# Repeating loads at the head, the first statistics between maximum and index, and a PSUM copy moved from VectorE to ScalarE

## Chip, cores and metric

One core of a Trainium2 chip runs the whole program. The metric is the device time of one execution, in microseconds; several executions are measured and their median is given. The engines are TensorE (PE in the profile; PEld is its weight load), VectorE (DVE), ScalarE (ACT), GpSimd (POOL) and SyncE (SP), which here only issues transfers. An engine's queue of instructions carries a small q (ACTq, SPq) where it issues a transfer.

## What is computed

x has 512 x 512 tokens of 128 channels, in float32. Two layers follow each other. Only the first matters for the change:

```python
xn = ln(x)
a = sigmoid((xn @ Wa1 + ba1) * (xn @ Wa2 + ba2))     # 16 channels
b = sigmoid((xn @ Wb1 + bb1) * (xn @ Wb2 + bb2))     # 16 channels
g = sigmoid(xn @ Wg + bg)                            # 128 channels
z = einsum('bikc,bkjc->bijc', a, b)
x = x + g * (ln(z) * ln2_g + ln2_b) @ Wz + bz
```

The second layer normalises each token again, computes 64 logits per token (one per expert), and per expert keeps those with the highest softmax weight; they are pooled, run through a small network of that expert, and added back to their tokens. Of it the change touches the place where the 8 highest logits of a group and their positions are found.

## The kernel before

The tokens are worked in groups of 8 columns by 128 rows (a tile of 128 partitions x 8 x 128 values, 512 KB); there are 256 groups. The work has a head, two loops over the groups, and a tail for the chosen tokens. Every engine has its own program, written out by hand; they meet through semaphores. An engine executes its program in order, so a wait holds everything that is written behind it.

**The head (lines 389 to 401, 642 to 647, 775 to 795, 1295 to 1305).** SP issues 14 loads of weights and biases, the last of them bz (L401), and then goes straight on to the loads of x (L410). ScalarE's queue issues 24 loads: eight times Wz into 16 partitions each, and eight times the columns ln2_g and ln2_b (L643 to L645), so that each of the 8 token slots of a group has its copy. VectorE and TensorE wait until all weights have landed (L775, L1295, the count WEIGHT_DMAS), fold them together (VectorE's first instruction is L777), and then start the first loop.

**The first loop (body1 of each engine)** runs over chunks of 16 groups; u is the group within its chunk. Per group VectorE takes bn_stats of 8 token rows (L868), a chain of small instructions for the reciprocal root of the variance (for two groups at a time, in the even group; its last steps are L813 and L841), the product of the projections (L863) and one of the eight normalisations (L912); GpSimd does the other seven (L524). TensorE transposes the normalised tokens (L1324) and projects them (L1327). ScalarE moves what TensorE makes out of PSUM: the gate's sigmoid (L664), the projections (L668), the transposed tokens (L673), and writes sigmoid(product) of a and b into b_flat (L681). L668 waits until VectorE's product of two groups earlier has read its buffer.

In groups 4 to 11 of a chunk TensorE also transposes the a of the chunk before, in four quarters of 4 channels (L1342), into PSUM banks 6 and 7 in turn. VectorE copies each quarter into the buffer at_out (L924), at its own u of 10, 12, 14 and 0; SP stores it to aT_dram (L420 to L423), at its own u of 13, 15, 1 and 3, behind the load of x of the same u. There is one at_out, so a copy waits for the store of the quarter before; TensorE waits for a copy before it writes that bank again (L1339).

**Between the loops** aT_dram is read back, and z of the first slab of 256 columns is made.

**The second loop (body2 of each engine)** runs over the same 256 groups. Per group n VectorE multiplies the two halves of h in PSUM with the gate (L1015, L1023), finds the 8 largest logits of group n - 4 (L1031, the maximum) and their positions (L1035, the index: the engine runs it as a value load and a search), every second group scales the logits of group n - 3 (L1044; ScalarE does the others, L729), and takes bn_stats of the new y (L1050), between which stands the chain of small instructions for the root (L818 to L823, L800 to L813; the chain of two groups in the even one). GpSimd adds x to the gated values in two halves (L590, which raises y_low, and L592, which raises y_ready), and, at u of 1 in each four, sums z and its square (L548, L551), at u of 3 prepares the next normalised z (L568, L572). The first four bn_stats wait for y_low. ScalarE takes the exponential of the logits of group n - 4 in place (L745), after the index is done (cand_done); TensorE writes the next transposed logits over them (L1400) after exp_done.

The order on VectorE at this place:

```python
V.max(out=cand[:, b, s, 0:K], in_=psum[:, 6, :]).then_inc(max_done, 1)
...
V.max_index(out=place[:, b, s], in_max=cand[:, b, s, 0:K], in_values=psum[:, 6, :]).then_inc(cand_done, 1)
...
    dve.wait_ge(y_low, n + 1)
...
stats(0)
chain(2)
```

Of the kernel before, what the change touches and what calls it, by code (L numbers as in the profile page):

```python
# [52 lines left out]
def build(nc, x, Wa1, ba1, Wa2, ba2, Wb1, bb1, Wb2, bb2, ln2_g, ln2_b, Wg, bg, Wz, bz,  # L53
# [32 lines left out]
    with ctx:  # L86
# [300 lines left out]
        WEIGHT_DMAS = 5 + 4 + 1 + 2 + 1 + 1 + 3 * GT  # L387
# [251 lines left out]
        def _(act):  # L639
            A = nc.scalar  # L640

            for j in range(GT):
                act.dma_start(wz_raw[j * C:(j + 1) * C, :], Wz).then_inc(weights_in, 16)  # L643
                act.dma_start(ln2_col[j * C:(j + 1) * C, 0:1], ln2_g.unsqueeze(1)).then_inc(weights_in, 16)
                act.dma_start(ln2_col[j * C:(j + 1) * C, 1:2], ln2_b.unsqueeze(1)).then_inc(weights_in, 16)  # L645
# [4 lines left out]
            def body1(r):  # L650
                for u in range(U1):
                    n = r * U1 + u
                    for half in range(2):
# [16 lines left out]
                        if valid(n):  # L670
                            act.wait_ge(xt_psum, 2 * n + half + 1)
                            since(act, proj_ready, 2 * (n - 1) + half + 1)
                            A.activation(xT1[:, half], psum[:, half, :], ACT.Copy, bias=1.0).then_inc(xt_ready, 1)  # L673
                    m, v = n - 3, (u - 3) % U1
# [97 lines left out]
        def _(dve):  # L772
# [70 lines left out]
            def body1(r):  # L843
                for u in range(U1):
# [73 lines left out]
                    rm, w = chunk_of(r, u, 5), (u - 5) % U1  # L918
                    if w in (5, 7, 9, 11) and valid(rm - 1, NCHUNK):
                        q = (w - 5) // 2  # L920
                        dve.wait_ge(at_psum, 4 * (rm - 1) + q + 1 + 16)
                        since(dve, aT_stored, (4 * (rm - 1) + q) * 16)
                        dve.sem_inc(dve_gate, 1)
                        V.tensor_copy(at_out, psum[:, 6 + q % 2, :].rearrange("p (c i) -> p c i", i=P)  # L924
                                      ).then_inc(at_out_ready, 1)
# [58 lines left out]
            def body2(r, h, rr):  # L984
                for u in range(U2):
# [40 lines left out]
                    if valid(m):  # L1026
# [4 lines left out]
                        V.max(out=cand[:, b, s, 0:K], in_=psum[:, 6, :]).then_inc(max_done, 1)  # L1031
                    if valid(m):
# [13 lines left out]
                    bn = valid(n)  # L1046

                    def stats(t):
                        if bn:
                            last = V.bn_stats(st2[:, u // 2 % 2, u % 2 * GT + t], yg[:, u % NX, t])  # L1050
                            if t == GT - 1:
                                last.then_inc(ybn_done, 1)

                    if bn:
                        dve.wait_ge(y_low, n + 1)
# [4 lines left out]
                    stats(0)  # L1060
# [453 lines left out]
```

## Time and profile before

| what | value |
|---|---|
| median of 3 runs | 2855.85 us (2851.41 to 2858.16) |
| the profiled execution, device time | 2850.01 us |
| its span in the profile | 2848.3 us |
| first loop | about 26 to 1060 us of the span |
| second loop | about 1155 to 2710 us of the span |
| VectorE busy | 2471.4 us, 87% of the span |
| TensorE busy | 2449.9 us, 86% |
| GpSimd busy | 1836.3 us, 64% |
| ScalarE busy | 1572.0 us, 55% |
| DMA traffic | 763.53 MB, 268 GB/s over the span |

The profile is of one execution. Each engine's busy time is a union of its instructions' spans. An instruction's span can begin a little before the one ahead of it on the same engine ends, because they overlap in the pipeline; so the distance from one start to the next, and not the span, is what an instruction takes of its queue. A wait is put down to what ended it.

### The profile page before, as it was taken

To read this page: it belongs to the slowest core of one execution; us is meant where nothing else is said; L and a number is where in the kernel's file an instruction comes from. 1 tells how busy PE (TensorE), PEld (TensorE's weight loads), DVE (VectorE), ACT (ScalarE), POOL (GpSimd) and SP (SyncE) were. 2 spreads that over 40 slices of the span, in tenths; PEclk is the share of its full clock that TensorE was granted. 3 is DMA by queue.
4 is the path that set the end of the run, shared out by engine and by line. 5 is a ranking of instruction groups with operands and counts; after the bars stand their busy time and mean duration, and the time that the engine had idled before them with its cause. 6 is when DMAs were issued, how large, how long until landed. Compare 5 with 4: busy or idle time off the path is not lost. (4 is left out here: it accounts for less than half of the span.)

```text
span 2848.3 us, 74950 instructions
## 1 busy us (share of the span) xinstructions
PE 2449.9 (86%) x16595; PEld 2031.7 (71%) x16595; DVE 2471.4 (87%) x9763; ACT 1572.0 (55%) x4032; POOL 1836.3 (64%) x2714
## 2 busy tenths in 40 slices
PE   5999999999999995898998888889998989988816
PEld 4888888888888883677776676667776767766614
DVE  6999999999999981799999889899998999999941
ACT  3877777777777771354554444455544445545410
POOL 4888888888888782565666555566655656655530
PEclk9999999999999998999999999999999999999957
DMA  5988888888888874788887787778888888889916
GB/s 168 278 283 269 285 279 276 277 270 265 281 278 274 273 251 131 245 295 275 292 289 272 268 276 271 274 268 287 292 271 274 283 269 290 288 301 369 361 34 241
DMA packets 276377, 763.53 MB, mean 268 GB/s; under 512 B 45594, under 2 KB 78812, under 8 KB 275932
## 3 DMA queue, kind: packets, MB, share of 16 engines
q1 hardware_dynamic: 246988, 740.20, 77.2%
q10 hardware_dynamic: 28560, 19.35, 2.3%
q8 instruction: 104, 1.70, 0.2%
q14 instruction: 213, 1.74, 0.2%
q0 software_dynamic: 512, 0.53, 0.1%
HBM read 472.00 MB, written 287.97 MB: 267 GB/s over the span
## 5 line engine op out<-in xcount | busy, mean ns | idle before, releaser
L524 POOL TENSOR_SCALAR arena<-arena 128x128 f32<-128x128 f32 x1792 | 858.3, 493 | 203.1 <-DVE arena L841 203.1
L1327 PE MATMUL psum<-w_all,arena 128*128 128x192 f32 x4096 | 911.3, 328 | 0.1
L590 POOL TENSOR_TENSOR arena<-arena 128x512 f32<-128x512 f32 x256 | 326.3, 1275 | 569.4 <-DVE arena L1015 376.5
L1327 PEld LDWEIGHTS psum<-w_all,arena 128*128 128x128 f32 x4096 | 631.3, 194 | 39.5 <-ACT arena L673 0.4
L1324 PE MATMUL psum<-ident,arena 128*128 128x128 f32 x2048 | 570.0, 279 | 80.2 <-POOL arena L524 47.9
L736 ACT ACTIVATE arena<-psum 128x1024 f32<-128x1024 f32 x256 | 267.1, 1043 | 475.7 <-PE psum L1408 466.2
L1050 DVE BATCH_NORM_STATS2 arena<-arena 128x6 f32<-128x128 f32 x2048 | 502.7, 281 | 7.4 <-POOL arena L590 5.0
L868 DVE BATCH_NORM_STATS2 arena<-arena 128x6 f32<-128x128 f32 x2048 | 506.3, 279 | 0.4 <-issue 0.3
L1408 PE MATMUL psum<-w_exp,arena 128*128 128x64 f32 x4096 | 489.7, 273 | 0.0
L1408 PEld LDWEIGHTS psum<-w_exp,arena 128*128 128x128 f32 x4096 | 482.3, 193 | 0.0
L1369 PE MATMUL psum<-arena 64*128 64x512 f32 x1024 | 299.3, 662 | 142.8 <-DVE arena L1023 140.7
L664 ACT ACTIVATE arena<-psum 128x512 f32<-128x512 f32 x512 | 306.6, 599 | 159.4 <-PE psum L1327 143.8
L1324 PEld LDWEIGHTS psum<-ident,arena 128*128 128x128 f32 x2048 | 288.5, 141 | 134.4 <-POOL arena L524 74.9
L1393 PEld LDWEIGHTS psum<-ident,arena 128*128 128x128 f32 x2048 | 238.5, 145 | 131.6 <-POOL arena L590 39.1
L592 POOL TENSOR_TENSOR arena<-arena 128x512 f32<-128x512 f32 x256 | 324.4, 1267 | 0.0
L1393 PE MATMUL psum<-ident,arena 128*128 128x128 f32 x2048 | 296.5, 284 | 31.7 <-ACT arena L736 16.0
L673 ACT ACTIVATE arena<-psum 128x512 f32<-128x512 f32 x512 | 309.2, 604 | 10.2 <-PE psum L1324 10.2
L1356 PEld LDWEIGHTS psum<-b_flat,arena 128*128 128x128 f32 x1024 | 194.1, 200 | 147.9 <-issue 109.3
L1356 PE MATMUL psum<-b_flat,arena 128*128 (+1 forms) x1024 | 269.1, 409 | 32.5 <-DMA arena<-aT_dram 28.3
L729 ACT ACTIVATE arena<-psum,arena 128x64 f32<-128x64 f32 x1024 | 223.0, 328 | 65.9 <-PE psum L1400 21.9
L745 ACT ACTIVATE psum<-psum,arena 128x512 f32<-128x512 f32 x256 | 169.5, 662 | 131.0 <-DVE arena L1035 121.5
L668 ACT ACTIVATE arena<-psum 128x256 f32<-128x256 f32 x512 | 197.4, 386 | 79.6 <-DVE arena L863 69.3
(187 smaller groups left out, 3250.7 us busy)
## 6 DMA issues: line engine op xcount, KB each, us to landing
arena<-in_x_dram SPq DMA_DIRECT2D x512, 512.0 KB, 5.2
gate_dram<-arena SPq DMA_DIRECT2D x256, 512.0 KB, 5.7
arena<-gate_dram SPq DMA_DIRECT2D x256, 512.0 KB, 5.8
out_dram<-arena SPq DMA_DIRECT2D x256, 512.0 KB, 3.3
arena<-aT_dram SPq DMA_DIRECT2D x128, 256.0 KB, 5.5
aT_dram<-arena SPq DMA_DIRECT2D x64, 256.0 KB, 2.5
b_flat<-in_L_ffn_weight_dram ACTq DMA_DIRECT2D x64, 256.0 KB, 6.3
b_flat<-in_L_ffn_weight_dram SPq DMA_DIRECT2D x32, 512.0 KB, 11.4
```

What stands on the lines that cost most here:

```text
L524: norm = G.tensor_scalar(x_in[:, s, t], x_in[:, s, t], norm1[:, par, 0, i + t:i + t + 1], norm1[:, par, 1, i + t:i + t + 1], ALU.mult, ALU ...
L590: G.tensor_tensor(yg[:, s, 0:HT], yg[:, s, 0:HT], xg[:, s, 0:HT], ALU.add).then_inc(y_low, 1)
L592: G.tensor_tensor(yg[:, s, HT:GT], yg[:, s, HT:GT], xg[:, s, HT:GT], ALU.add).then_inc(y_ready, 1)
L664: A.activation(g_out[:, v % 4, half * HT:(half + 1) * HT].rearrange("p (b t) c -> p b t c", b=2), banks[:, :, :, 4 * C:], ACT.Sigmoid).the ...
L673: A.activation(xT1[:, half], psum[:, half, :], ACT.Copy, bias=1.0).then_inc(xt_ready, 1)
L868: last = V.bn_stats(st1[:, u // 2 % 2, u % 2 * GT + t], x_in[:, u % NX1, t])
L1050: last = V.bn_stats(st2[:, u // 2 % 2, u % 2 * GT + t], yg[:, u % NX, t])
L1324: xt = PE.transpose(psum[:, half, t * P:(t + 1) * P], x_in[:, u % NX1, half * HT + t], ident[:, :])
L1327: pr = PE.matmul(psum[:, 2 + 2 * half + t // 2, at:at + 4 * C + CZ], xT1[:, half, t * P:(t + 1) * P], w_all[:, :], start=True, stop=True)
L1356: last = PE.matmul(psum[:, bank, 0:SLAB], at_in[:, slot, k], ba_all[:, k, c, z_cols(slab)], start=(k == 0), stop=(k == KB - 1))
L1393: last = PE.transpose(psum[:, 2 + t // HT, t % HT * P:(t % HT + 1) * P], yg[:, v % NX, t], ident[:, :])
L1408: last = PE.matmul(psum[:, 4 + v % 2, t * E:(t + 1) * E], yT[:, t * P:(t + 1) * P], w_exp[:, :], start=True, stop=True)
```

## The change

Three edits. At the head the 24 loads of ScalarE's queue become three, each with a source that repeats 8 times; the count of weight loads becomes 5 + 4 + 1 + 2 + 1 + 1 + 3. In the first loop the copy of the transposed a into at_out goes from VectorE (lag 5) to ScalarE (lag 1): it stands at ScalarE's u of 6, 8, 10 and 12, behind the copy of the transposed tokens and ahead of the sigmoid of a and b. In the second loop the wait for y_low and the first bn_stats of a group move from behind the logits to between the maximum and the index.

```diff
@@ @@
-        WEIGHT_DMAS = 5 + 4 + 1 + 2 + 1 + 1 + 3 * GT
+        WEIGHT_DMAS = 5 + 4 + 1 + 2 + 1 + 1 + 3
@@ @@
-            for j in range(GT):
-                act.dma_start(wz_raw[j * C:(j + 1) * C, :], Wz).then_inc(weights_in, 16)
-                act.dma_start(ln2_col[j * C:(j + 1) * C, 0:1], ln2_g.unsqueeze(1)).then_inc(weights_in, 16)
-                act.dma_start(ln2_col[j * C:(j + 1) * C, 1:2], ln2_b.unsqueeze(1)).then_inc(weights_in, 16)
+            act.dma_start(wz_raw, Wz.unsqueeze(0).to_broadcast([GT, C, CZ])).then_inc(weights_in, 16)
+            act.dma_start(ln2_col[:, 0:1], ln2_g.unsqueeze(1).unsqueeze(0).to_broadcast([GT, C, 1])).then_inc(weights_in, 16)
+            act.dma_start(ln2_col[:, 1:2], ln2_b.unsqueeze(1).unsqueeze(0).to_broadcast([GT, C, 1])).then_inc(weights_in, 16)
@@ @@
                             A.activation(xT1[:, half], psum[:, half, :], ACT.Copy, bias=1.0).then_inc(xt_ready, 1)
+                    rm, w = chunk_of(r, u, 1), (u - 1) % U1
+                    if w in (5, 7, 9, 11) and valid(rm - 1, NCHUNK):
+                        q = (w - 5) // 2
+                        act.wait_ge(at_psum, 4 * (rm - 1) + q + 1 + 16)
+                        since(act, aT_stored, (4 * (rm - 1) + q) * 16)
+                        act.sem_inc(act_gate, 1)
+                        A.activation(at_out, psum[:, 6 + q % 2, :].rearrange("p (c i) -> p c i", i=P), ACT.Copy
+                                     ).then_inc(at_out_ready, 1)
                     m, v = n - 3, (u - 3) % U1
@@ @@
-                    rm, w = chunk_of(r, u, 5), (u - 5) % U1
-                    if w in (5, 7, 9, 11) and valid(rm - 1, NCHUNK):
-                        q = (w - 5) // 2
-                        dve.wait_ge(at_psum, 4 * (rm - 1) + q + 1 + 16)
-                        since(dve, aT_stored, (4 * (rm - 1) + q) * 16)
-                        dve.sem_inc(dve_gate, 1)
-                        V.tensor_copy(at_out, psum[:, 6 + q % 2, :].rearrange("p (c i) -> p c i", i=P)
-                                      ).then_inc(at_out_ready, 1)
@@ @@
                         V.max(out=cand[:, b, s, 0:K], in_=psum[:, 6, :]).then_inc(max_done, 1)
+                    bn = valid(n)
+
+                    def stats(t):
...
+                    if bn:
+                        dve.wait_ge(y_low, n + 1)
+                    stats(0)
                     if valid(m):
                         dve.wait_ge(max_done, m + 1)
                         dve.sem_inc(dve_gate, 1)
@@ @@
-                    if bn:
-                        dve.wait_ge(y_low, n + 1)
                     if u == 2:
                         finish(0)
                     if u == 3:
                         finish(6)
-                    stats(0)
                     chain(2)
```

## Rows read from the trace of the kernel before

**Rows 1.** the page's head: the span of the profiled execution

```profile
span 2848.3 us, 74950 instructions
```

**Rows 2.** busy time by stretch: start:end, length, each engine's busy us, granted clock, DMA, GB/s

```profile
142.00:1000.00 858.00, 795.29 (x5276) 716.84 (x5274) 802.03 (x3642) 651.28 (x1478) 708.30 (x1480) 1.00 0.85 276
...
1200.00:2600.00 1400.00, 1247.92 (x8390) 984.51 (x8388) 1305.29 (x4652) 688.42 (x1990) 842.14 (x781) 0.98 0.83 283
```

**Rows 3.** timeline of the head: start us, length us, engine, line, operation

```profile
6.57 0.43 SPq L401 DMA_DIRECT2D arena<-in_L_conv_bz_dram  x1
...
12.30 0.54 ACTq L645 DMA_DIRECT2D arena<-in_L_conv_ln_b_dram  x1
18.62 0.29 DVE L777 TENSOR_SCALAR arena<-arena 128x128 f32<-128x128 f32 x1 [18.62 <-DMA arena<-in_L_conv_ln_b_dram]
```

**Rows 4.** transfers issued in 0 to 40 us: line, count, size, us to landing

```profile
w_z_dram<-arena ACTq DMA_DIRECT2D x1, 256.0 KB, 2.1
```

**Rows 5.** groups by line, 142 to 1000 us: busy us, mean ns; idle us, releaser

```profile
L673 ACT ACTIVATE arena<-psum 128x512 f32<-128x512 f32 x423 | 255.5, 604 | 0.0
...
L668 ACT ACTIVATE arena<-psum 128x256 f32<-128x256 f32 x422 | 162.9, 386 | 73.4 <-DVE arena L863 64.0
...
L924 DVE COPY arena<-psum 128x512 f32<-128x512 f32 x53 | 36.7, 692 | 7.3 <-issue 2.3
```

**Rows 6.** timeline of VectorE around one copy, 510.5 to 512.3 us

```profile
510.85 0.16 DVE L813 SCALAR_TENSOR_TENSOR arena<-arena 128x16 f32<-128x16 f32 x1
511.15 0.69 DVE L924 COPY arena<-psum 128x512 f32<-128x512 f32 x1
511.76 0.16 DVE L841 SCALAR_TENSOR_TENSOR arena<-arena 128x16 f32<-128x16 f32 x1
```

**Rows 7.** timeline of ScalarE, the same stretch

```profile
511.04 0.43 ACT L681 ACTIVATE b_flat<-arena 128x256 f32 x1
511.92 0.60 ACT L664 ACTIVATE arena<-psum 128x512 f32<-128x512 f32 x1 [0.45 <-PE psum L1327]
```

**Rows 8.** groups by line, VectorE, 1200 to 2600 us

```profile
L822 DVE SCALAR_TENSOR_TENSOR arena<-arena 128x16 f32<-128x16 f32 x115 | 51.2, 445 | 0.0
...
L1035 DVE MATCH_VALUE_LOAD arena<-arena,psum 128x8 f32 x229 | 21.1, 92 | 38.7 <-issue 5.6
```

**Rows 9.** timeline of an even group behind the sums of z

```profile
1805.15 0.68 DVE L1031 MAX8 arena<-psum 128x8 f32<-128x512 f32 x1
1805.19 1.27 POOL L590 TENSOR_TENSOR arena<-arena 128x512 f32<-128x512 f32 x1
...
1805.98 0.09 DVE L1035 MATCH_VALUE_LOAD arena<-arena,psum 128x8 f32 x1
...
1806.41 1.27 POOL L592 TENSOR_TENSOR arena<-arena 128x512 f32<-128x512 f32 x1
1806.67 0.28 DVE L1050 BATCH_NORM_STATS2 arena<-arena 128x6 f32<-128x128 f32 x1
1806.86 0.85 DVE L822 SCALAR_TENSOR_TENSOR arena<-arena 128x16 f32<-128x16 f32 x1
```

**Rows 10.** timeline of an odd group; the last row is from TensorE's own timeline

```profile
1811.68 1.27 POOL L590 TENSOR_TENSOR arena<-arena 128x512 f32<-128x512 f32 x1 [4.00 <-DVE arena L1015]
1812.10 0.69 DVE L1031 MAX8 arena<-psum 128x8 f32<-128x512 f32 x1
...
1812.94 0.09 DVE L1035 MATCH_VALUE_LOAD arena<-arena,psum 128x8 f32 x1
...
1813.82 0.66 ACT L745 ACTIVATE psum<-psum,arena 128x512 f32<-128x512 f32 x1 [0.79 <-DVE arena L1035]
...
1814.74 0.63 PE L1400 MATMUL psum<-ident,arena 128*128 128x128 f32 x4
```

**Rows 11.** timelines of GpSimd and VectorE in the other kind of even group

```profile
1816.71 1.32 POOL L590 TENSOR_TENSOR arena<-arena 128x512 f32<-128x512 f32 x1
...
1817.41 0.68 DVE L1031 MAX8 arena<-psum 128x8 f32<-128x512 f32 x1
```

More of the change, by code:

```diff
@@ L1031, in body2 @@
                         V.max(out=cand[:, b, s, 0:K], in_=psum[:, 6, :]).then_inc(max_done, 1)
+                    bn = valid(n)
+                    def stats(t):
+                        if bn:
+                            last = V.bn_stats(st2[:, u // 2 % 2, u % 2 * GT + t], yg[:, u % NX, t])
+                            if t == GT - 1:
+                                last.then_inc(ybn_done, 1)
+                    if bn:
+                        dve.wait_ge(y_low, n + 1)
+                    stats(0)
                     if valid(m):
@@ L1045, in body2 @@
                                         root.unsqueeze(2).to_broadcast([P, GT, E]), ALU.mult).then_inc(logit_ready, 1)
-                    bn = valid(n)
-                    def stats(t):
-                        if bn:
[L1050 to L1054, printed above, removed]
-                        dve.wait_ge(y_low, n + 1)
                     if u == 2:
```

## The prediction

> **What bounds the kernel now.** I read the span first [rows 1] and then the busy time by stretches [rows 2]. The first loop over the groups (the stretch 142 to 1000) has VectorE busy 802 of 858 us and TensorE 795; ScalarE has 651, GpSimd 708, the DMA engines 0.85. The second loop (1200 to 2600) has VectorE busy 1305 of 1400 us, TensorE 1248, GpSimd 842, ScalarE 688. So VectorE is the fullest engine in both, TensorE a close second in the first. The groups of instructions by line tell which of the two leads: ScalarE's copy of the projections, L668, idles 73 us, of which 64 us are put down to VectorE's product L863 [rows 5]. ScalarE feeds TensorE there, so TensorE is paced by VectorE, and a microsecond taken off VectorE's queue is a microsecond of that loop as long as TensorE has the room: 62.7 of 858 us, 7%. The head is a chain of its own: VectorE's first instruction starts at 18.62 us, released by a load of ln_b [rows 3].
>
> **The head.** Eight copies each of Wz, ln2_g and ln2_b are issued one by one from ScalarE's queue, the last at 12.30, 0.54 us for its issue [rows 3]. With three repeating loads that queue is done by about 2.5 us. What is late next is SP's own queue: its last weight, bz, is issued at 6.57 [rows 3], just ahead of the first x. How long bz takes to land the trace does not say. The lower end is w_z, issued with nothing beside it, which lands in 2.1 us [rows 4]: 8.7 us, a gain of 9.9. The far end is the ln_b load itself, issued at 12.30 among the x loads and landed by 18.62, 6.3 us: 12.9, a gain of 5.7. Bz has nothing ahead of it but small loads and the x loads come behind it in its queue, so it is nearest to the first; I take 9.4. The number of 4-byte pieces stays the same (8 x 16 become 128). Everything behind the first VectorE instruction then moves up together; the first x loads wait for no weight.
>
> **The copy of the transposed a.** Removed from VectorE: 64 copies of 128x512 at 692 ns, with 7.3 us of idle time ahead of 53 of them [rows 5]. Its place in the queue shows what one takes: L813 starts at 510.85, the copy at 511.15, L841 at 511.76 [rows 6]. The 0.30 between L813 and the copy stays, because L841 needs L813's result as well; the 0.61 from the copy to L841 goes. Of the 64, the four of the last chunk stand behind the last group, where each waits for the store before it, and save nothing. So 60 x 0.60 = 36 us. The upper end is (36.7 + 7.3) / 53 = 0.83 each, 50 us; the lower end is nothing, if something else holds the loop (rivals).
>
> Added to ScalarE: 64 copies of the same shape. The same engine makes the same kind of copy, L673, in 604 ns [rows 5]. Where it is put, before L681, ScalarE is idle 0.45 us ahead of the next L664, waiting for TensorE's L1327 [rows 7]; instructions of ScalarE overlap a little, so a 604 ns copy takes 0.5 to 0.6 us of its queue. It fits to within 0.05 to 0.15 us, under TensorE's matmuls, and I cost it at nothing; without that cover it is 60 x 0.5 = 30 us. It waits for at_psum (TensorE made that quarter one group earlier) and for the store of the quarter before, two groups earlier; queued behind it are L681 and the next L664. Who waits for it: SP, whose aT store stands ahead of the next x load, and TensorE at the quarter after next. L681 starts at 511.04 and VectorE's copy at 511.15 [rows 6, 7], so the copy is made at the same moment as before, and SP's queue behind it keeps its order and time.
>
> **The first statistics ahead of the index.** Today VectorE idles between maximum and index for the maximum's own result: 38.7 us before the value load of 229 groups [rows 8], 0.17 each, 43 us for 256. The change puts the first bn_stats (0.19 of the queue, from its start at 1806.67 to the next at 1806.86 [rows 9]) into that gap, but with it the wait for y_low, GpSimd's L590; queued behind that wait are the index, the logits and everything else on VectorE, and ScalarE's exponential waits for the index.
>
> In an odd group the maximum runs 1812.10 to 1812.79 and L590 ends at 1812.95 [rows 10]. The statistics start at about 1812.98, the index at 1813.18 instead of 1812.94: 0.24 later, less the 0.2 that is taken out further down, 0.04 lost. In an even group behind GpSimd's sums of z the maximum ends at 1805.83, but L590 only at 1806.46 [rows 9]: the index would start at 1806.69 instead of 1805.98, 0.71 later, 0.51 net. But what follows is not free to start: the small L822 starts at 1806.86 and takes 0.85, until GpSimd's L592 ends at 1807.68 [rows 9]. Over the loop L822 has a mean of 445 ns [rows 8], where the like L841 takes 0.16 us [rows 6]. The late index ends at about 1807.4, still inside L592, so L822 ends where it ended before: loss zero. In the other even groups L590 ends (1818.03) as the maximum ends (1818.09) [rows 11]; the index keeps its time, L822 arrives 0.18 earlier, waits for L592 and ends at the old time: gain zero. The 0.04 of the odd groups goes the same way, since GpSimd's row of work from the odd L590 to the even L592 sets the even group's time. I take 0, with 12 us either way: 12 us won if L822 of the other 64 even groups moved up freely by 0.18, 5 us lost by 126 x 0.04, and some room.
>
> The Trainium skill's page "SBUF — State Buffer", section "Who interferes with whom", says that a VectorE instruction with two SBUF inputs and a GpSimd instruction that reads SBUF exclude each other, the later one blocking fully until the first is done. By it the even groups win nothing and the sum below stays; were L822's 0.85 us chance, it would be 12 us better. The trace agrees with the page in where L822 ends.
>
> **The sum.** -9.4 - 36 + 0 = -45.4 us. The profiled execution took 2850.0 (a span of 2848.3 and 1.7 around it) and would take 2804.6; it lies 0.2% below the median of the three runs, 2855.85. Against the median: 2810.5.
>
> **The rivals.** (1) Phase two wins too: if GpSimd's spans end later in the profile than y_low is really raised, and L822 is not held by L592, each of 252 groups saves 0.15 us, 38 us: 2773. For it speaks that GpSimd's spans are rough; against it L822's length. (2) ScalarE's copy pushes TensorE: the 0.45 us gap [rows 7] is just too small, and TensorE then waits for L664's and L673's buffers. All 30 us of cover would come back: 2840. For it speaks that TensorE is at 93% already; against it that L668's 64 us of waiting for VectorE [rows 5] shrink by the same change. (3) The change doesn't do what it says: the copies are off the path, because transfers at 0.85 hold the first loop; only the head is won: 2846. Against it stands L668's wait. (4) Slower: in the second loop the whole delay of the index is handed on. Its place is the odd group's exponential: it runs 1813.82 to 1814.48, and TensorE's transposes of the next logits, which overwrite its bank, start at 1814.74 [rows 10]; a delay of 0.24 eats that margin, and 0.71 in a quarter of the groups goes beyond it. Price: 126 x 0.24 + 63 x 0.71 = 75 us, in all +30: 2885. It decides from 45.4 / 252 = 0.18 us per group. Against it stands that TensorE has slack before it next waits for VectorE.
>
> **How the numbers follow.** Forecast 0.59, with a range of its own from 2796 (copies at their upper end) to 2828 (head 5.7; copies 0.45 each, with the overrun of 0.15 on ScalarE, 27; 5 lost in the second loop); rival 1 0.15, rival 2 0.12, rival 3 0.06, rival 4 0.08. The range from 2772 to 2840 takes in the forecast and rivals 1 and 2 and leaves out 0.14. Within 0.2% (5.7 us, about what a measurement of this kernel can tell from no change) lies only a mixture, rival 3 with less from the head: 0.05. Slower: 0.08. Faster: 0.87.
>
> **What would show it.** In the changed kernel's profile: VectorE's first instruction near 9 us; no COPY in VectorE's first loop, a ScalarE copy of about 600 ns ahead of the sigmoid of a and b, and the distance from one group to the next 0.6 us shorter on VectorE at the four copies of each chunk; L664 still released by L1327 and not the other way round. In the second loop: the idle time before the value load near zero, a wait for L590 before the first statistics in its place, L822 longer than 445 ns on average, and the time from one L1015 to the one two groups later unchanged. Wrong would be: a TensorE idle behind L673 in the first loop (rival 2), or a second loop that is shorter (1) or longer (4) by more than 12 us.

## The result, and the profile after

The changed kernel takes 2845.7 us (median of 6 runs, 2840.15 to 2847.86) against 2855.55 for the kernel before on the same chip: a ratio of 0.9962, 95% interval 0.9952 to 0.9973. It is 9.85 us faster. The forecast was 45.4 us, and the range ended at 2840. Of the three terms the head came (9.9 us), the order of the statistics cost nothing, and the copies, forecast at 36 us, gave nothing that shows in the time.

The span of the profiled execution after (2845.97 us of device time), to be read against [rows 1]:

```profile
span 2844.3 us, 74908 instructions
```

The head of after as a timeline, which answers to [rows 3]. Bz is issued at 7.18, has landed by 8.68, and releases VectorE's first instruction (now L784) 9.9 us earlier than before:

```profile
2.75 0.60 ACTq L644 DMA_DIRECT2D arena<-in_L_conv_ln_b_dram  x1
...
7.18 0.43 SPq L401 DMA_DIRECT2D arena<-in_L_conv_bz_dram  x1
...
8.68 0.28 DVE L784 TENSOR_SCALAR arena<-arena 128x128 f32<-128x128 f32 x1 [8.68 <-DMA arena<-in_L_conv_bz_dram]
```

Busy time by stretches of after; the first two rows answer to [rows 2], the columns are the same:

```profile
142.00:1000.00 858.00, 807.03 (x5281) 726.12 (x5280) 779.51 (x3593) 673.01 (x1532) 704.87 (x1479) 0.98 0.86 277
1200.00:2600.00 1400.00, 1272.60 (x8380) 993.33 (x8379) 1279.61 (x4648) 689.88 (x1991) 839.04 (x777) 0.96 0.83 284
200.00:900.00 700.00, 658.45 (x4304) 592.69 (x4305) 637.10 (x2937) 549.89 (x1251) 574.46 (x1204) 0.98 0.85 275
```

And the stretch 200 to 900 of the kernel before, for the third row:

```profile
200.00:900.00 700.00, 648.93 (x4304) 585.09 (x4303) 653.51 (x2969) 531.27 (x1205) 577.49 (x1206) 1.00 0.86 277
```

This pair holds the whole question. In 700 us VectorE is busy 16.4 us less, and TensorE has made the same 4304 matmuls: the work taken off VectorE has in this pair turned into idle time of VectorE. TensorE for its part is busy 9.5 us longer for the same matmuls, at a mean granted clock of 0.98 instead of 1.00.

Groups by line of after, 142 to 1000 us, which answer to [rows 5] (L667 was L668, L672 was L673; L679 is the new copy):

```profile
L672 ACT ACTIVATE arena<-psum 128x512 f32<-128x512 f32 x423 | 254.8, 602 | 0.0
L663 ACT ACTIVATE arena<-psum 128x512 f32<-128x512 f32 x423 | 253.3, 599 | 115.9 <-PE psum L1326 108.9 <-DMA gate_dram<-arena 2.2
L667 ACT ACTIVATE arena<-psum 128x256 f32<-128x256 f32 x422 | 162.5, 385 | 69.1 <-DVE arena L870 63.5
...
L679 ACT ACTIVATE arena<-psum 128x512 f32<-128x512 f32 x52 | 32.7, 629 | 0.0
L825 DVE TENSOR_TENSOR arena<-arena 128x16 f32<-128x16 f32 x105 | 23.1, 220 | 28.7 <-issue 17.0 <-POOL arena L524 11.5
```

The copy has moved and costs ScalarE 629 ns without any idle time of its own. But L667 still waits 63.5 us for VectorE's product (64.0 before), and in the last row a new idle time stands: 28.7 us of VectorE ahead of L825, the first instruction of the chain of small ones, 17.0 of it put down to "issue". In the kernel before the same place (L818) had 5.5 us of "issue" and 7.2 of L524 in the waits of VectorE. TensorE, too, waits differently: longer behind ScalarE's L672 (L673 before), which the prediction had named as a sign that it was wrong. From its waits, 142 to 1000 us (total us, times, longest), before and after:

```profile
PE psum L1324 <- POOL arena L524: 33.2, 62, 0.9
PE psum L1324 <- ACT arena L673: 23.6, 16, 2.6
```

```profile
PE psum L1323 <- ACT arena L672: 39.1, 31, 2.9
...
PE psum L1323 <- POOL arena L524: 4.0, 13, 0.4
```

So the next thing to look at is when L825 waits.

### The profile page after: what moved, and what is told of

The parts are those of the page before. It is cut to its first block and busy times, and to the rows that moved or that the text cites. A ratio compares the mean times of both kernels' runs of the same rounds, so it can differ in the third digit from the quotient of the medians.

```text
span 2844.3 us, 74908 instructions
## 1 busy us (share of the span) xinstructions
PE 2492.0 (88%) x16595; PEld 2052.9 (72%) x16595; DVE 2419.6 (85%) x9699; ACT 1600.7 (56%) x4096; POOL 1833.7 (64%) x2714
## 5 line engine op out<-in xcount | busy, mean ns | idle before, releaser
L524 POOL TENSOR_SCALAR arena<-arena 128x128 f32<-128x128 f32 x1792 | 855.4, 492 | 194.2 <-DVE arena L848 194.2
L1326 PE MATMUL psum<-w_all,arena 128*128 128x192 f32 x4096 | 921.8, 330 | 0.1
L590 POOL TENSOR_TENSOR arena<-arena 128x512 f32<-128x512 f32 x256 | 326.1, 1274 | 571.0 <-DVE arena L1014 381.4
L1326 PEld LDWEIGHTS psum<-w_all,arena 128*128 128x128 f32 x4096 | 636.8, 196 | 40.8 <-ACT arena L672 0.3
L1035 DVE BATCH_NORM_STATS2 arena<-arena 128x6 f32<-128x128 f32 x2048 | 518.3, 283 | 67.7 <-POOL arena L590 65.2
L875 DVE BATCH_NORM_STATS2 arena<-arena 128x6 f32<-128x128 f32 x2048 | 508.0, 279 | 5.7 <-issue 3.8
L663 ACT ACTIVATE arena<-psum 128x512 f32<-128x512 f32 x512 | 306.6, 599 | 137.7 <-PE psum L1326 129.2
L672 ACT ACTIVATE arena<-psum 128x512 f32<-128x512 f32 x512 | 308.2, 602 | 10.2 <-PE psum L1323 10.2
L736 ACT ACTIVATE arena<-psum,arena 128x64 f32<-128x64 f32 x1024 | 223.7, 329 | 66.8 <-issue 25.3
L667 ACT ACTIVATE arena<-psum 128x256 f32<-128x256 f32 x512 | 197.0, 385 | 75.0 <-DVE arena L870 68.4
```

Of the source, the lines that this page charges most:

```text
L524: norm = G.tensor_scalar(x_in[:, s, t], x_in[:, s, t], norm1[:, par, 0, i + t:i + t + 1], norm1[:, par, 1, i + t:i + t + 1], ALU.mult, ALU ...
L590: G.tensor_tensor(yg[:, s, 0:HT], yg[:, s, 0:HT], xg[:, s, 0:HT], ALU.add).then_inc(y_low, 1)
L663: A.activation(g_out[:, v % 4, half * HT:(half + 1) * HT].rearrange("p (b t) c -> p b t c", b=2), banks[:, :, :, 4 * C:], ACT.Sigmoid).the ...
L875: last = V.bn_stats(st1[:, u // 2 % 2, u % 2 * GT + t], x_in[:, u % NX1, t])
L1326: pr = PE.matmul(psum[:, 2 + 2 * half + t // 2, at:at + 4 * C + CZ], xT1[:, half, t * P:(t + 1) * P], w_all[:, :], start=True, stop=True)
```

## Where the microseconds went: the turn of VectorE's loop

The timeline of VectorE in after, around the step from one chunk of 16 groups to the next. L919 is the last instruction of VectorE in this round. The rows of ScalarE and TensorE behind it are from their own timelines:

```profile
650.52 0.37 DVE L919 TENSOR_SCALAR arena<-arena 128x128 f32<-128x128 f32 x1
653.23 0.19 DVE L825 TENSOR_TENSOR arena<-arena 128x16 f32<-128x16 f32 x1 [2.34 <-issue]
...
656.25 0.38 ACT L667 ACTIVATE arena<-psum 128x256 f32<-128x256 f32 x1 [2.63 <-DVE arena L870]
...
657.22 0.45 PE L1323 MATMUL psum<-ident,arena 128*128 128x128 f32 x1 [2.60 <-ACT arena L672]
```

The same step in the kernel before (L912, L818, L668, L673 are the same instructions):

```profile
658.80 0.69 DVE L924 COPY arena<-psum 128x512 f32<-128x512 f32 x1
...
661.49 0.44 DVE L912 TENSOR_SCALAR arena<-arena 128x128 f32<-128x128 f32 x1
663.21 0.39 DVE L818 TENSOR_TENSOR arena<-arena 128x16 f32<-128x16 f32 x1 [1.28 <-POOL arena L524]
...
666.43 0.38 ACT L668 ACTIVATE arena<-psum 128x256 f32<-128x256 f32 x1 [1.81 <-DVE arena L863]
...
667.40 0.30 PE L1324 MATMUL psum<-ident,arena 128*128 128x128 f32 x1 [1.78 <-ACT arena L673]
```

VectorE, ScalarE, GpSimd and SyncE run the chunks as a loop that jumps back once per chunk (L335; 14 chunks lie inside it, so 13 jumps); TensorE's first loop is already written out. The trace's records of VectorE's sequencer, which count as no busy time, show what the jump takes: in after the branch stands at 649.62 and the next record at 652.87, 3.25 us; in before 659.74 and 662.85, 3.11 us. Over the 13 jumps the median is 2.98 us before and 3.18 after. The other three engines take 0.24 to 0.32 us for the same jump; a round of theirs has 138 to 315 records, a round of VectorE's 547 before and 531 after. While the sequencer stands, VectorE can only work off what was already queued. Before, that lasted to 661.93, the end of L912; the copy of the third quarter (L924) was part of the queue ahead of the product, and VectorE was idle 1.28 us. After, the queue ends at 650.89 and VectorE is idle 2.34 us. Then the chain is late: ScalarE's L667 waits for the product, TensorE for L667 and L672. TensorE's standstill at this place is 1.3 to 1.8 us before (2.6 once in 13) and 2.0 to 2.9 after. In a second profile of the kernel before, taken with its repeat below, it is 2.2 us in four of 13.

The Trainium skill's page "Runtime: NRT & Kernel Launch", section "Instruction fetch mechanics", says that a taken branch to a place outside what an engine holds of its program makes it wait for a fetch of the target, and that kernels therefore prefer to be written out. The 3 us between branch and next record agree with it.

The second half is TensorE's clock. Windows of one us each in after, around that standstill (TensorE stops at 654.6 and starts at 657.22; the column after GpSimd is the granted clock):

```profile
655.00:656.00 1.00, 0.00 (x0) 0.00 (x0) 0.89 (x4) 0.00 (x0) 0.13 (x1) 1.00 1.03 401
656.00:657.00 1.00, 0.00 (x0) 0.00 (x0) 1.00 (x7) 0.75 (x2) 0.00 (x0) 0.86 1.04 426
657.00:658.00 1.00, 0.78 (x3) 0.81 (x4) 0.88 (x6) 1.00 (x4) 0.00 (x0) 0.50 0.80 311
658.00:659.00 1.00, 1.00 (x5) 0.82 (x5) 0.68 (x4) 1.00 (x3) 0.60 (x2) 0.50 0.26 107
659.00:660.00 1.00, 1.00 (x5) 0.91 (x4) 1.00 (x5) 0.17 (x1) 1.00 (x2) 0.50 0.08 33
660.00:661.00 1.00, 1.00 (x9) 0.96 (x8) 1.00 (x6) 0.23 (x1) 1.00 (x4) 0.94 0.89 252
```

TensorE stood still for 2.6 us, the granted clock fell to 0.50 (1.2 GHz instead of 2.4), and stayed there for 3.4 us; nine matmuls fit into the last window and five into each of the two before it. In the whole first loop such stretches add up to 3.4 us in before (one of them) and 27.3 us in after (eight). These two lie apart more than most: the eight profiles that have the four copies on VectorE and its first loop as a loop show none to three such stretches, the four with the copies on ScalarE three to eight.

So a chunk is about 65 us long in both kernels, while at the four copies themselves VectorE gained: from one group's first bn_stats to the next group's, the medians at u = 10, 12, 14 and 0 fell from 5.63, 5.61, 5.61 and 5.74 to 5.04, 5.28, 5.04 and 4.67. At the turn (u = 15) it rose from 3.78 to 4.97, at u = 1 from 2.56 to 3.19, at u = 2 from 5.03 to 5.44.

## The experiments

Ratios are to runs of the kernel before on the same chip, with 95% intervals.

**The parts one at a time.** First the loads of the head alone.

```diff
-            for j in range(GT):
-                act.dma_start(wz_raw[j * C:(j + 1) * C, :], Wz).then_inc(weights_in, 16)
...
+            act.dma_start(wz_raw, Wz.unsqueeze(0).to_broadcast([GT, C, CZ])).then_inc(weights_in, 16)
```

> The kernel before with the three repeating loads alone. Theory A (the head is the whole of the measured gain; in the first loop the copy's gain is lost again where VectorE turns from one chunk to the next) expects the first VectorE instruction near 8.7 us instead of 18.62 and 10 us less in all, near 2846. Theory B (the copy does win its 36 us, and the new order on VectorE in the second loop loses as much) expects the same 10 us here. If it gives less than 6 us, both are wrong about the head.

Measured: 2846.68 us, 0.9977 (0.9964 to 0.9990), 7.8 us less; VectorE's first instruction starts at 8.71. The copy alone:

```diff
-                        V.tensor_copy(at_out, psum[:, 6 + q % 2, :].rearrange("p (c i) -> p c i", i=P)
+                        A.activation(at_out, psum[:, 6 + q % 2, :].rearrange("p (c i) -> p c i", i=P), ACT.Copy
```

> The kernel before with the copy of the transposed a moved to ScalarE alone. Theory A expects no gain: chunks of the first loop stay near 65 us, VectorE idles 2.0 to 2.4 us instead of 1.2 ahead of its first small instruction of a chunk, TensorE then stands still for some 2.6 us and its granted clock shows 0.5 for some us behind that; total within 6 us of before, 2850 to 2861. Theory B expects 36 us less, near 2820.

Measured: 2855.77 us, 1.0009 (0.9999 to 1.0019). By itself, too, the copy's move gives nothing in the time; chunks of 64 to 66 us, TensorE's standstill at the turn mostly 2.2 to 2.6 us, 20.5 us at half clock in six stretches. The new order alone:

```diff
+                    if bn:
+                        dve.wait_ge(y_low, n + 1)
+                    stats(0)
                     if valid(m):
                         dve.wait_ge(max_done, m + 1)
...
-                    if bn:
-                        dve.wait_ge(y_low, n + 1)
...
-                    stats(0)
```

> The kernel before with the first statistics between maximum and index alone. Theory A expects 5 us more, as 128 odd groups go from 4.95 to 4.99 us and even groups stay: near 2860. Theory B expects 30 us or more on top, 2880 to 2890, out of the wait for y_low. The prediction's own term was 0, with 12 us either way.

Measured: 2870.16 us, 1.0057 (1.0042 to 1.0071), 15.7 us more, between the two expectations; it is taken up again below. Head and copy without the order:

```diff
-                    if bn:
-                        dve.wait_ge(y_low, n + 1)
-                    stats(0)
                     if valid(m):
```

> The changed kernel without the new order: repeating loads and the copy on ScalarE alone. If the new order costs in the changed kernel what it cost alone (e3, 16 us), this takes 2830. If it costs what the odd groups show (0.05 us in each of 128), 2840. If it costs nothing here, 2846.

Measured: 2844.57 us, 0.9968 (0.9956 to 0.9981). In the changed kernel the order costs nothing that can be told apart (0.9962 with it).

**The turn taken away.** The changed kernel, with VectorE's first loop written out:

```diff
-            phase1(dve, body1)
+            for r in range(NCHUNK + 2):
+                body1(r)
```

> The changed kernel with VectorE's first loop written out flat, 18 chunk bodies without a branch back, nothing else. Theory A: no turn is left, so no idle 2.3 us and no half clock behind it; a chunk of 65.0 us becomes the sum of VectorE's own work, 61 to 62 us, and the total falls by 40 to 56 us, to 2790 to 2806. Rival C (TensorE and ScalarE hold the loop, because product and sigmoid of a and b wait for each other, and the turn only shows it): chunks stay within 1 us of 65 and the total within 8 us of 2845.7.

Measured: 2790.0 us, 0.9772 (0.9756 to 0.9787), 55.7 us less than the changed kernel. Chunks of about 61.3 us, no half clock in the first loop. The same edit on the kernel before, with the copies on VectorE:

> The kernel before with VectorE's first loop written out flat, nothing else. The flat form of the changed kernel (e4) had chunks of 61.1 us; flat also takes the register arithmetic out of the waits. Theory A (the copies are on VectorE's path, and only the turn hid that) expects chunks 2.4 us longer than those, 63.5, and a total near 2834. Rival C (the copies were never on the path) expects the same 61 to 62 us as e4 and a total of 2800 to 2812.

Measured: 2806.61 us, 0.9821 (0.9804 to 0.9839). The chunks came out at about 61.4 us: theory A, which had the copies on VectorE's path, missed, and both figures are those of rival C. ScalarE's wait for the product, from which the prediction read that VectorE leads, falls to 25.3 us here, with the copies still on VectorE (142 to 1000 us):

```profile
ACT arena L668 <- DVE arena L863: 25.3, 73, 1.0
```

The stretch 200 to 900 of the changed kernel written out shows what holds the loop instead:

```profile
200.00:900.00 700.00, 683.74 (x4566) 619.09 (x4565) 658.29 (x3110) 581.97 (x1326) 621.35 (x1281) 1.00 0.90 293
```

And of the kernel before written out:

```profile
200.00:900.00 700.00, 680.38 (x4541) 616.12 (x4540) 671.16 (x3136) 558.61 (x1273) 617.73 (x1273) 1.00 0.90 291
```

Written out, TensorE is busy 97 to 98% of the stretch: it is the bound, and 12.9 us more work on VectorE cost 25 matmuls, about 4 us. From group 0 to 255 the two take 972.1 and 976.1 us. One pair of profiles is not enough for a few us, though: the four profiles with the copies on ScalarE and the first loop written out take 967.3 to 972.1 us, 7 us less than the 976.1 on average. As a loop, the eight profiles with the copies on VectorE take 1023.8 to 1029.4 us and the four with the copies on ScalarE 1018.5 to 1022.4, again 7 us less on average. So the copies are worth some 7 us of the first loop either way. The DMA engines' share of 0.90 and 291 GB/s also shows that transfers did not hold the loop at 0.85.

**The cover put back.** The changed kernel with the third quarter's copy, the one ahead of the turn, left on VectorE (the first pair of lines is ScalarE's program, the rest VectorE's):

```diff
-                    if w in (5, 7, 9, 11) and valid(rm - 1, NCHUNK):
+                    if w in (5, 7, 11) and valid(rm - 1, NCHUNK):
+                    if w == 9 and valid(rm - 1, NCHUNK):
...
+                        V.tensor_copy(at_out, psum[:, 6 + q % 2, :].rearrange("p (c i) -> p c i", i=P)
```

> The changed kernel, but the third quarter's copy stays on VectorE, where it stands just ahead of the turn; ScalarE makes the other three. Theory A (the copy there kept VectorE busy while its queue of instructions went ahead to the branch and fetched the loop's start) expects the gap at the turn, from the last bn_stats of a chunk to the first of the next, back from 2.7 to 3.1 us to 1.9 to 2.3 us, no half clock in the first loop, chunks of 63.0 to 63.4 us, and a total of 2818 to 2826. Rival C expects chunks near 65 and a total within 5 us of 2845.7.

Measured: 2840.71 us, 0.9950 (0.9934 to 0.9966), 3 to 5 us better than the changed kernel, with intervals that overlap, and well short of what was expected. The first loop, from group 0 to 255, takes 1013.8 us instead of 1022.4. Where VectorE's gap at the turn went back to 1.9 to 2.3 us the chunk behind it took 63.5 to 64.5 us; in 4 of 13 it stayed at 2.8 to 3.1, with the clock at 0.50 behind it, and the chunk took 64.7 to 65.8. One copy is cover, but not a reliable one.

**Half the turns.** The changed kernel with two chunks in each round of VectorE's loop, so 6 jumps instead of 13:

```diff
-            phase1(dve, body1)
+            for r in range(2):
+                body1(r)
+            with dve.Fori(1, NCHUNK // 2) as rr:
+                body1(rr * 2)
+                body1(rr * 2 + 1)
+            for r in range(NCHUNK, NCHUNK + 2):
+                body1(r)
```

> The changed kernel with two chunks in VectorE's loop body, so 7 turns for 14, register arithmetic kept. Theory A: each turn that goes saves its 2.2 us of idle time and, where it stood, the half clock behind it (0.7 us), 7 x 2.2 to 3 = 15 to 21 us: 2825 to 2831. Rival C: within 5 us of 2845.7. If it saves much less than 15 us, most of what e4 gained came from the register arithmetic and not from the turn.

Measured: 2818.78 us, 0.9875 (0.9856 to 0.9893): 27 us less, more than expected. The profile puts 19.5 us of it into the first loop (1002.9 from group 0 to 255 instead of 1022.4), 2.8 us for each of the 7 jumps; most of the rest is a shorter second loop (1526.2 instead of 1532.6 from group 4 to 255), in which nothing was edited. A jump costs its standstill and, often, the slow stretch behind it. The remaining 6 jumps would be 17 us at that price, and writing the loop out takes 30.8 off its first loop. Some 14 us of that edit are therefore something other than the jump, and they lie away from the turn: the ten groups from u = 4 to 13 take a median of 39.0 us in the changed kernel, 38.9 here and 38.0 written out. A loop computes the values that its waits ask for (1656 register instructions of VectorE's sequencer in 12 chunks of the changed kernel), and a written-out one has them as constants (none). That this is the reason no run here separates.

**The clock by itself.** The changed kernel with 8 transposes of the identity on TensorE ahead of group 13 of each chunk, where the standstill begins. They go into a bank whose content has been copied out, and nothing reads them:

```diff
+                    if u == 13 and valid(r - 1, NCHUNK) and loads:
+                        pe.wait_ge(at_out_ready, 4 * (r - 1) + 3)
+                        for i in range(8):
+                            PE.transpose(psum[:, 6, i % 4 * P:(i % 4 + 1) * P], ident[:, :], ident[:, :])
```

> The changed kernel with eight transposes of the identity matrix on TensorE ahead of group 13 of each chunk, where it stands still for 2.0 to 2.9 us at VectorE's turn; nobody reads them. Theory A (the standstill at the turn lets the clock fall to 1.2 GHz for 3.4 us, and that is part of what eats the copy's gain) expects the standstill cut below 1.9 us, no half clock in the first loop but for one or two chunks, chunks of 64.4 us instead of 65.0, and 7 to 14 us less: 2832 to 2839. If the clock does not matter, or if it falls just the same, within 4 us of 2845.7.

Measured: 2839.9 us, 0.9939 (0.9922 to 0.9957), about 6 us better than the changed kernel (the two intervals just overlap), although TensorE makes 120 matmuls more, 0.7% of its 16595. TensorE's timeline at a turn of this kernel:

```profile
650.13 1.04 PE L1315 MATMUL psum<-ident 128*128 128x128 f32 x8
652.92 0.30 PE L1327 MATMUL psum<-ident,arena 128*128 128x128 f32 x1 [1.75 <-ACT arena L672]
```

And its stretch 142 to 1000, with the columns of [rows 2]:

```profile
142.00:1000.00 858.00, 814.29 (x5430) 734.21 (x5429) 787.30 (x3625) 680.93 (x1545) 712.53 (x1491) 1.00 0.86 279
```

The wait itself is as long as before (1.04 of filling and 1.75 of idling are 2.8 us), but TensorE is idle only 1.2 to 1.8 us of it, the granted clock stays at 1.00, and there is no half clock left in the first loop. From group 0 to 255 it takes 1015.4 us instead of 1022.4, or 1020.1 on average over the four profiles with the copies on ScalarE. So the clock accounts for 5 to 7 of the 36 us.

**The order's 16 us.** Two repeats on one chip, the order alone once more and the kernel before once more:

> The new order alone once more (the kernel of e3, which came out 16 us slower, where the changed kernel with and without the order, 2845.7 and 2844.6, differ by 1). If the 16 us belong to this program, again 2866 to 2874; if it was the chip's state in that call, 2854 to 2862. In the profile, the sum of the second loop from group 4 to group 255 is to be set beside those of the others, 1526 to 1546.

> The kernel before, unchanged, as a measure of what the same program varies by from profile to profile: second loop from group 4 to group 255 between 1520 and 1545 us, first loop 1020 to 1030, no half clock in the first loop but for at most two chunks.

Measured: 2871.84 us, 1.0053 (1.0036 to 1.0070), and 2859.04 us, 1.0007 (0.9994 to 1.0020). The 16 us are real and belong to that program. Head and copy in the old order, with the first loop written out:

```diff
-            phase1(dve, body1)
+            for r in range(NCHUNK + 2):
+                body1(r)
```

> The kernel of e4 (changed, VectorE's first loop flat) with the old order in the second loop. If the new order costs 0.05 us in each odd group and gives nothing back, 6 us less than e4: 2784. If it costs 16 us, 2774. If it gives something in even groups, 2790 or more.

Measured: 2788.28 us, 0.9756 (0.9737 to 0.9774), against 0.9772 with the new order: no difference. Then the two missing pairs. Head and order, the copy on VectorE:

```diff
                     if even:
                         chain(12)
+                    rm, w = chunk_of(r, u, 5), (u - 5) % U1
+                    if w in (5, 7, 9, 11) and valid(rm - 1, NCHUNK):
...
+                        V.tensor_copy(at_out, psum[:, 6 + q % 2, :].rearrange("p (c i) -> p c i", i=P)
```

> Before with the repeating loads and the new order, the copy left on VectorE. The order alone measured +16 us on the kernel before and about nothing where the copy is on ScalarE. Theory A (the 16 us hang on VectorE's own program, which this kernel shares with the order alone; the loads sit in other queues): 2871 - 8 = 2863. Theory B (the head's earlier start takes the 16 us away): 2846.

Measured: 2858.81 us, 1.0014 (0.9999 to 1.0028). Against the head alone (0.9977) the order still costs about 10 us. Copy and order, the head as before:

```diff
-        WEIGHT_DMAS = 5 + 4 + 1 + 2 + 1 + 1 + 3
+        WEIGHT_DMAS = 5 + 4 + 1 + 2 + 1 + 1 + 3 * GT
...
+            for j in range(GT):
+                act.dma_start(wz_raw[j * C:(j + 1) * C, :], Wz).then_inc(weights_in, 16)
```

> Before with the copy on ScalarE and the new order, the head as before. Theory A (VectorE's program without the copy is the one of the changed kernel, where the order costs nothing): 2855.8 + 1 = 2857. Theory B (the head takes the 16 us away, the copy has no part in it): 2872.

Measured: 2853.66 us, 0.9994 (0.9983 to 1.0005): nothing lost. So the order costs 10 to 16 us where the copy stands in VectorE's first-loop program and nothing where it does not, although no instruction of the second loop differs between the two. Next VectorE's second loop written out, in the new order on the kernel before:

```diff
-            phase2(dve, body2)
+            for r in range(NSLAB * GS // U2 + 1):
+                body2(r, r // (GS // U2), r % (GS // U2))
```

> Before with the new order, VectorE's second loop written out (no turns). Theory A (the 16 us are lost at the turns of VectorE's second loop): the same as the kernel before with its second loop written out, within 5 us, some 2840. Rival (they are lost in the groups themselves): 16 us above it.

Measured: 2810.38 us, 0.9835 (0.9816 to 0.9855). The same edit in the old order:

> Before with VectorE's second loop written out. The groups around its turns are longer than the others by about 2.5 us per slab of 32 groups, seven slabs: 10 to 20 us less, 2835 to 2846, if the turn is what makes them longer; 2856 if it is the work of those groups.

Measured: 2814.59 us, 0.9851 (0.9829 to 0.9872). The edit brings 41.5 us, twice to four times what was expected of it. With the second loop's jumps gone the order no longer costs anything (it is 4 us the better, within the intervals). In VectorE's waits, 1200 to 2600 us (total us, times, longest), the order-alone kernel has:

```profile
DVE arena L802 <- issue: 8.4, 14, 1.9
DVE arena L818 <- issue: 4.9, 1, 4.9
```

and in the kernel before with its second loop written out, where L818 has no such row:

```profile
DVE arena L802 <- issue: 1.9, 5, 0.4
```

These waits have no releaser, and they change their line from program to program; the kernel before has others of the kind (5.6 us at L1035), so they do not carry the 16 us by themselves. Taken over the slabs of 32 groups, the second loop is 12.7 us longer in the three profiles with the new order and the copy on VectorE (1545.8 from group 4 to 255 on average) than in three with the old order there (1533.1), and about 11 of that lie in the groups on either side of the loop's two jumps per slab.

The records of VectorE's sequencer narrow it down. The loop inside a slab stands seven times in VectorE's program, once for each slab from 1 to 7, with the same instructions but for the last (323 records a round, 305 in the last) and two jumps each (L346). In the three profiles with the old order and the copy on VectorE the jumps of slabs 2, 3 and 5 take 2.8 to 3.3 us and those of the other four 0.3. With the new order the jumps of slab 7 are long too, 2.8 to 5.2 us. Its groups, 224 to 255, then take 193.7 us on average instead of 178.6; no other slab grows by more than 0.3 us. In the five profiles with all copies on ScalarE and both loops kept (three with the new order, two with the old) slabs 2, 4, 5 and 7 have the long jumps either way; in the kernel with two chunks a round slab 4 has short ones, and its second loop takes 1526.2 us against 1532.6 in the changed kernel. So the order costs where it makes the jumps of slab 7 long, and nothing where they already are. VectorE behind the first of these jumps in the order-alone kernel, where the branch stands at 2577.54:

```profile
2580.71 0.69 DVE L1015 TENSOR_TENSOR arena<-psum,arena 128x512 f32<-128x512 f32 x1 [1.58 <-issue]
2586.30 0.19 DVE L818 TENSOR_TENSOR arena<-arena 128x16 f32<-128x16 f32 x1 [4.89 <-issue]
```

And in the kernel before, where it stands at 2572.34:

```profile
2573.80 0.67 DVE L1015 TENSOR_TENSOR arena<-psum,arena 128x512 f32<-128x512 f32 x1
2574.39 0.44 DVE L818 TENSOR_TENSOR arena<-arena 128x16 f32<-128x16 f32 x1
```

Equal loops in one program have short jumps or long ones, and an edit elsewhere changes which. That it does so by moving where their instructions lie is argued from this, and was not shown.

**Both loops written out.** Head and copy in the old order, then all three parts:

```diff
-            phase1(dve, body1)
+            for r in range(NCHUNK + 2):
+                body1(r)
...
-            phase2(dve, body2)
+            for r in range(NSLAB * GS // U2 + 1):
+                body2(r, r // (GS // U2), r % (GS // U2))
```

> Head and copy of the change, the old order, both of VectorE's loops written out. If the two loops' turns cost what they cost apart: 2788.3 (first loop alone) - 41.5 (second loop alone, on the kernel before) = 2747. Rival (without the turns another engine binds in the second loop): 2760 and more.

> The changed kernel with both of VectorE's loops written out. With the turns gone the new order gained 4 us in the second loop (2810.4 against 2814.6), so 2743 against the 2747 of the old order. Rival (order as priced on paper, nothing): the same as the old order within 2 us.

Measured: 2741.02 us, 0.9595 (0.9572 to 0.9618), and 2744.73 us, 0.9602 (0.9579 to 0.9625). The two edits add up and a little more (2747 was expected of the old order); the 4 us expected of the new one did not come, the intervals of the two orders overlap, and both beat the kernel before and the changed one by over 100 us, ten times what the change itself brought.

## Why the prediction was wrong

- **The head** was right: forecast 9.4, measured 9.9 in the profile and 7.8 us in time by itself. Bz was late next, as said. It landed in 1.5 us, below the 2.1 taken as the lower end, but was issued 0.6 us later than in the kernel before (7.18 against 6.57); that these two cancel is luck.
- **The step that failed** is the one that turned VectorE's queue into time: "a microsecond taken off VectorE's queue is a microsecond of that loop as long as TensorE has the room: 62.7 of 858 us, 7%". The row it was read from does not measure VectorE's load: L668's wait for the product was 64.0 us before, 63.5 with the copies gone from VectorE, and 25.3 with the copies still there and the loop written out. And the room was read as a mean over the loop. TensorE's idle time is about 4.7 us in a chunk of 65, and 3.0 of those belong to the form of VectorE's loop: written out, the kernel before leaves 1.7 us in a chunk of 61.4. At the turn, work taken from VectorE does not win them, because VectorE's own sequencer waits there. And the copy of the third quarter was not load there but cover: the gap from a chunk's last bn_stats to the next chunk's first grew from a median of 1.98 to 3.10 us when it went, and with that copy put back it was 1.9 to 2.3 us in 9 of 13.
- **36 us became 7 in the first loop and about 0 in the time.** In the pair shown, VectorE's 16.4 us per 700 went into its idle time; what TensorE gained in idle time (51.1 to 41.6 us) it lost again by being busy 9.5 us longer for the same matmuls, at half clock. The clock stood in no term of the sum; with the half clock filled away the loop is 5 to 7 us shorter. The 7 us that the first loop wins on average do not reach the time: the two profiles with the copies on ScalarE and the old order have a second loop of 1537.6 us on average, from group 4 to 255, against 1533.1 with the copies on VectorE, and four slabs with long jumps instead of three.
- **ScalarE's copy at no cost** held: 629 ns, no idle time ahead of it, and L663 still waits 108.9 us for L1326. TensorE's wait behind L672 did grow, from 23.6 to 39.1 us, the sign named for rival 2; but it stands for the most part at the turn, where L667 waits for VectorE's product, and with VectorE's loop written out and the same copies on ScalarE it is 12.3 us.
- **The order at 0** held in the changed kernel; the second loop takes 1532.6 us from group 4 to 255 (1526.8 before), and from one L1015 to the one two groups later it is 11.6 or 12.1 us, by the kind of group, in both. The row that was to show it went the other way: L829 (L822 before, [rows 8]) fell to 326 ns, and the wait for L590 stands ahead of the first statistics:

```profile
L1035 DVE BATCH_NORM_STATS2 arena<-arena 128x6 f32<-128x128 f32 x1828 | 463.6, 283 | 60.7 <-POOL arena L590 59.4
...
L829 DVE SCALAR_TENSOR_TENSOR arena<-arena 128x16 f32<-128x16 f32 x115 | 37.5, 326 | 0.0
```

  The 12 us either way did not hold the 16 us that the same edit costs on the kernel before.
- **The rivals.** The time came out at rival 3's 2846, by another way: the copies were all but off the path, but because of the form of VectorE's loop, TensorE's own work and its clock, not of transfers. A rival in which TensorE or the loop's turn is the bound was missing.

## What to carry to other kernels

Where an engine's share of busy time leaves room, look where in the loop the room lies before filling it: here much of it sat at one place per round, and part of the work that was removed had been covering it. A jump back can stop its engine's issuing for some 3 us, where the same jump elsewhere takes 0.3, so read the sequencer's records of each loop; work that is queued ahead of a long jump hides part of it, and writing the loop out or putting two rounds into one is worth trying before any instruction is moved. A standstill of TensorE of two to three us was in many cases followed by a stretch at half clock, which cost the first loop 5 to 7 us over 13 turns. And a difference of a few us between two profiles is read only after several profiles of either kind.

## What the hardware showed that was not expected

- VectorE's sequencer took a median of 2.98 us (before) and 3.18 us (after) from the branch of its first loop to its next record; ScalarE, GpSimd and SyncE took 0.24 to 0.32 us. Where 7 of VectorE's 13 were removed the first loop got 2.8 us shorter for each.
- Of the seven loops that make up VectorE's second loop, with all but the same instructions, three have jumps of 2.8 to 3.3 us and four of 0.3 in the kernel before; which are long changes with edits elsewhere in its program.
- After a standstill of 2.0 to 2.9 us TensorE's granted clock was 0.50 for 3.4 us at 8 of the 13 turns in the changed kernel; after the standstills of 1.2 to 1.8 us of the kernel before and of the filled one it stayed at 1.00.
- The same edit of the second loop cost 16 us or nothing, depending on an edit of the first loop whose code does not run there.
